# Three-part products cut by part and rescheduled: one wait per half, low weights last, identity loaded apart

## Chip, cores and metric

The kernel runs on the 8 cores of one Trainium2 chip. Two cores share a sequence of 1024 rows: each owns 512 rows (four tiles of 128), and the second core of a pair also computes the 512 rows ahead of its own, as a prefix. The first core gets zeros there, so all eight do the same work: eight tiles of stage 1. The metric is the device time of the slowest core in microseconds (us).

## The reference

Three residual blocks over x of shape (4, 1024, 512), all in float32:

```python
x = x + 0.5 * ffn(layernorm(x))      # x@W.T + b, plus a top-2 of 8 LoRA (rank 16) update with softmax gates
x = x + attn(layernorm(x))           # rms, q k v, w = exp(rms(k)), y = sigmoid(rms(q)) * cumsum(w*v)/cumsum(w)
                                     # then x + (u * silu(g)) @ w_out.T with u, g = y @ w_swiglu.T
x = x + 0.5 * ffn(layernorm(x))
```

The cumulative sums run over the sequence.

## The kernel before

Every float32 product is made of three passes of TensorE over operands that are split in a high and a low half: high times high (hh), high tokens times low weights (hl), low tokens times high weights (lh). ScalarE makes each high half (a copy that rounds), and VectorE or GpSimd makes the low half (source minus high), so a low half always comes after its high half. `mm3` (L404) issues the three passes for each of the four 128-row slices `kt` of the contraction.

The program has three stages. Stage 1 (L74 to L104) takes tiles 0 to 7 through the first ffn and through q, k, v; tiles 4 to 7 are the core's own. Stage 2 is the SwiGLU in passes of one 128-wide slice f. Stage 3, the tail, is the second ffn on the four own tiles; part of it lies under the last passes (the UNDER tables, keyed by pass). There is no planner at run time: every engine walks a list of `name:tile` entries written out by hand, in that order, and semaphores do the rest. An entry that waits holds everything behind it on its engine.

The entries, by engine. TensorE (PE): `T1`, `T2` transpose the normed tile; `AG` multiplies it by the LoRA A and gate weights (272 columns for the high tokens, 136 for the low); `WAa`, `WAb` are the two halves over kt of x@W.T; `TG` transposes the gated LoRA rows, `WB` multiplies them by LoRA B into the same accumulator; `K`, `V`, `Q` are products; `TPW`, `TPV`, `TW`, `TWV`, `TE` transpose sums, w, w*v and exp. VectorE (DVE): `st` statistics, `T1lo`, `T2lo`, `TGlo` low halves of what PE transposed, `choice` and `gating` the top-2 (six small instructions each), `x1` the residual, `wv`, `carry`, `scanw`, `scanv`, `den`, `recip`, `ymul`, `ylo` the cumulative sums and y, `lo:i` the low half of weight piece i, `rla`, `rlb`, `rlc` low halves of the first SwiGLU records. ScalarE (ACT): `norm`, `hi:i`, `T1hi`, `T2hi`, `TGhi`, `ex`, `ksq`, `kexp`, `qsq`, `qexp`, `yhi`, `rh`. GpSimd (POOL): `rstd`, `resid`, `lo:i`, `kscale`, `accw`, `accv`, `ylo`. SyncE (SP) issues all DMAs: `x:n` a tile of 256 KB, `piece:i` the resident weights in ten pieces, up to 512 KB each, through four staging buffers; a piece waits until its buffer's last piece is split. Piece 0 holds the A and gate weights, 1 and 2 the two halves of W, 3 LoRA B, 4 and 5 K, 6 and 7 V, 8 and 9 Q.

Before, the first tile's products wait for the low half of their piece (`res_wait`), and every product waits for the low half of its tokens:

```python
b, (hi, lo) = ag_bank(k, n), xt(k, n)
pe.wait_ge(S[f"xt_lo{SET[k]}"], n + 1)
```

`choice:1` cannot overwrite `gated` before `TG:0` is done (L788). Tile 0's `choice` also waits for `const` (identity, ones, iota) and for the gate bias. In stage 2 the last own tile's columns of the first two passes are multiplied last (`LATE_TOKS`, L567 to L574): PE waits there for `last_ylo` from `yloa:7` and `ylob:7`.

Of the kernel before, what the change touches and what calls it, by code (L numbers as in the profile page):

```python
# [154 lines left out]
def build_program(nc, x, resident, stream, bias, gate_bias, consts, out):  # L155
    with ExitStack() as ctx:
# [257 lines left out]
        def pe_from_x(pe, k, n, acc, o, kts=range(KT), stop=True):  # L414

            hi, lo = xt(k, n)
            for kt in kts:
                a, b = o + kt * D, o + (kt + 1) * D
                cols = slice(kt * P, (kt + 1) * P)
                last = mm3(pe, acc, hi[:, cols], lo[:, cols], res_hi[:, a:b], res_lo[:, a:b],  # L420
                           kt == 0, stop and kt == KT - 1)
            return last
# [7 lines left out]
        def pe_lora_a(pe, k, n):  # L430

            b, (hi, lo) = ag_bank(k, n), xt(k, n)
            pe.wait_ge(S[f"xt_lo{SET[k]}"], n + 1)
            for kt in range(KT):
                w, cols = slice(O_AG + kt * AG, O_AG + (kt + 1) * AG), slice(kt * P, (kt + 1) * P)
                if kt == KT - 1:
                    pe.matmul(b[:, 0:AG], lo[:, cols], res_hi[:, w], start=False, stop=False)
                last = pe.matmul(b[:, 0:2 * AG].rearrange("p (h a) -> p h a", h=2), hi[:, cols], res[:, :, w],
                                 start=kt == 0, stop=kt == KT - 1)
                if kt < KT - 1:  # L440
                    pe.matmul(b[:, 0:AG], lo[:, cols], res_hi[:, w], start=False, stop=False)
# [6 lines left out]
        def pe_lora_b(pe, k, n):  # L448
            pe.wait_ge(S[f"gt_lo{SET[k]}"], n + 1)
            mm3(pe, w_bank(k, n)[:, :], gt_hi[k][:, :], gt_lo[k][:, :], res_hi[:, O_B:O_K], res_lo[:, O_B:O_K],  # L450
                False, True).then_inc(S[f"wb_done{SET[k]}"], 1)

        def pe_stage1(pe, name, n):
# [1 line left out]
            if name == "T1":
                pe_transpose_norm(pe, 1, n)
            elif name == "AG":
                if n > 1:
                    pe.wait_ge(S["gated1"], n if n > 2 else 1)
                if m > 2:  # L460
                    pe.wait_ge(S["cumwv_ready"], m - 2)
                if n == 0:
                    res_wait(pe, O_W)
                pe_lora_a(pe, 1, n)
            elif name == "WAa":
# [2 lines left out]
                if n == 0:
                    res_wait(pe, O_W + HALF)
                pe.wait_ge(S["xt_lo1"], n + 1)  # L470
                pe_from_x(pe, 1, n, w_bank(1, n)[:, :], O_W, range(KT // 2))
            elif name == "WAb":
                if n == 0:
                    res_wait(pe, O_B)
                pe_from_x(pe, 1, n, w_bank(1, n)[:, :], O_W, range(KT // 2, KT), stop=False)
            elif name == "TG":
                if m > 1:
                    pe.wait_ge(S["cumw_ready"], m - 1)
                pe_lora_t(pe, 1, n)
            elif name == "WB":  # L480
                if n == 0:
                    res_wait(pe, O_K)
                pe_lora_b(pe, 1, n)
            elif name == "T2":
                pe_transpose_norm(pe, 2, n)
            elif name == "K":
                if n == 0:
                    res_wait(pe, O_V)
                pe.wait_ge(S["xt_lo2"], n + 1)
# [694 lines left out]
```

## Time and profile before

| what | value |
|---|---|
| time, median of 3 runs | 283.08 us (282.88 to 283.22) |
| the profiled execution | 282.75 us, span of its slowest core 280.9 us |
| cores | 278.9 to 280.9 us |
| PE busy | 270.9 us, 96% of the span |
| DVE, ACT, POOL busy | 179.9, 107.4, 80.4 us |

The profile has the slowest core, core 5. A span runs from a core's first to its last instruction; the time of the execution holds 1.85 us beside it. A busy PE is counted from modelled ends of matmuls. Rows of the timeline give start, duration, engine, line, operation, tiles, and in brackets the idle time of the engine just before and what ended it.

### The profile page before, as it was taken

The page shows a single profiled execution, that of the slowest core. Times are in us where ns is not written, and L with a number is a line of the kernel's source. Part 1 is how long each engine was busy: PE and PEld are TensorE (multiplying, and loading weights), DVE is VectorE, ACT ScalarE, POOL GpSimd, SP SyncE. Part 2 cuts the span into 40 slices and gives each one's busy share as a digit, 9 for nine tenths or more (in the row PEclk, how much of TensorE's full clock was granted, in tenths as well). Part 3 has the DMA queues.
Part 4 walks back from the last instruction along what each step waited for, and adds up shares of the span by engine and source line. Part 5 has one row for each costly group of instructions (what it writes and reads, how often), then busy time and mean ns, then how long its engine had stood idle before and what let it go on. Part 6 is the DMA issues. An engine that isn't in the chain of part 4 may idle for free.

```text
span 280.9 us, 4195 instructions; the slowest of 8 cores (278.9 to 280.9 us)
## 1 busy us (share of the span) xinstructions
PE 270.9 (96%) x1452; PEld 231.8 (83%) x1452; DVE 179.9 (64%) x436; ACT 107.4 (38%) x208; POOL 80.4 (29%) x138
## 2 busy tenths in 40 slices
PE   5798999989999999999999999999999999999995
PEld 5676888778888887899888888888899999999883
DVE  2558875555599999997755344455456635775583
ACT  2545664155664245514533333233335411222020
POOL 4667688866434355410000000000000001400320
PEclk9579999999999999999999999999999999999999
DMA  6964510150004200001442133333135000000021
GB/s 166 284 202 121 187 39 3 53 208 0 3 0 128 96 2 0 0 5 38 145 156 63 53 111 112 112 112 95 46 122 186 2 0 3 0 2 0 0 77 75
DMA packets 5924, 21.13 MB, mean 75 GB/s; under 512 B 784, under 2 KB 912, under 8 KB 5904
## 3 DMA queue, kind: packets, MB, share of 16 engines
q1 hardware_dynamic: 5904, 20.87, 23.0%
q8 instruction: 12, 0.20, 0.3%
q14 instruction: 8, 0.07, 0.1%
HBM read 19.82 MB, written 1.05 MB: 74 GB/s over the span
## 4 chain that ended last, share of the span: by engine, by line
PE 81%; DVE 6%; POOL 5%; issue 3%; DMA 2%; ACT 1%; SPq 0%; POOLq 0%; DVEq 0%; ACTq 0%
PE bank_o L405 9%; PE bank_o L407 9%; PE bank_o L406 9%; PE bank_u L405 5%; PE bank_u L407 5%; PE bank_u L406 5%; PE side_b L407 4%; PE side_b L405 4%; PE side_b L406 4%; PE bank_g L405 3%; PE bank_g L406 3%; PE bank_g L407 3%; PE side_a L405 3%; PE side_a L407 3%; PE side_a L406 3%
## 5 line engine op out<-in xcount | busy, mean ns | idle before, releaser
L980 POOL TENSOR_SCALAR ve<-mv 128x1 f32<-128x1 f32 x4 | 0.8, 190 | 138.4 <-DVE mv L766 138.3
L747 DVE TENSOR_TENSOR res<-raw,res 128x512 fp32r<-128x512 f32 (+2 forms) x34 | 24.3, 741 | 3.4 <-ACT res L611 2.8
L611 ACT ACTIVATE h_hi<-hid 128x256 fp32r<-128x256 f32 (+1 forms) x22 | 11.3, 515 | 38.0 <-DVE hid L939 38.0
L611 ACT ACTIVATE res<-raw 128x512 fp32r<-128x512 f32 (+2 forms) x36 | 23.3, 682 | 2.2 <-DMA raw<-resident 2.2
L747 DVE TENSOR_TENSOR h_lo<-hid,h_hi 128x256 fp32r<-128x256 f32 (+1 forms) x22 | 12.0, 546 | 12.8 <-ACT h_hi L611 12.8
L933 DVE SCALAR_TENSOR_TENSOR hid<-hid,bank_g 128x256 f32<-128x256 f32 (+1 forms) x14 | 7.2, 514 | 18.7 <-ACT hid L725 18.6
L646 ACT ACTIVATE norm<-x,shift,rs 128x512 f32<-128x512 f32 x16 | 13.0, 811 | 14.6 <-POOL shift L1000 14.6
L405 PE MATMUL bank_o<-res,xt_hi 128*128 128x512 f32 x40 | 16.9, 423 | 1.0 <-DVE xt_lo L747 1.0
L407 PE MATMUL bank_o<-res,xt_lo 128*128 128x512 f32 x40 | 16.2, 404 | 0.0
L406 PE MATMUL bank_o<-res,xt_hi 128*128 128x512 f32 x40 | 16.1, 402 | 0.0
L933 DVE SCALAR_TENSOR_TENSOR hid<-hid,side_a 128x512 f32<-128x512 f32 (+1 forms) x8 | 4.7, 587 | 17.8 <-ACT hid L725 17.6
L405 PE MATMUL bank_o<-res,h_hi 128*128 128x512 f32 x40 | 15.8, 394 | 0.0
L407 PE MATMUL bank_o<-res,h_lo 128*128 128x512 f32 x40 | 15.7, 392 | 0.0
L406 PE MATMUL bank_o<-res,h_hi 128*128 128x512 f32 x40 | 15.6, 390 | 0.0
L725 ACT ACTIVATE hid<-bank_g 128x256 f32<-128x256 f32 (+1 forms) x14 | 6.4, 460 | 23.4 <-PE bank_g L407 23.4
L764 DVE BATCH_NORM_STATS2 bn<-x 128x6 f32<-128x512 f32 x16 | 11.0, 690 | 4.0 <-DMA x<-x_rows 3.7
L405 PE MATMUL bank_u<-res,xt_hi 128*128 128x512 f32 x32 | 13.0, 406 | 0.1
L405 PE MATMUL side_b<-res,xt_hi 128*128 128x512 f32 x32 | 12.8, 400 | 0.0
L686 ACT ACTIVATE w_tok<-bank_u 128x512 f32<-128x512 f32 x8 | 4.8, 597 | 20.8 <-PE bank_u L407 17.5
L407 PE MATMUL bank_u<-res,xt_lo 128*128 128x512 f32 x32 | 12.5, 392 | 0.0
L407 PE MATMUL side_b<-res,xt_lo 128*128 128x512 f32 x32 | 12.5, 392 | 0.0
L406 PE MATMUL bank_u<-res,xt_hi 128*128 128x512 f32 x32 | 12.5, 389 | 0.0
(292 smaller groups left out, 867.7 us busy)
## 6 DMA issues: line engine op xcount, KB each, us to landing
raw<-stream SPq DMA_DIRECT2D x16, 768.0 KB, 4.7
raw<-resident SPq DMA_DIRECT2D x5, 512.0 KB, 5.1
x<-x_rows SPq DMA_DIRECT2D x8, 256.0 KB, 3.7
skip<-resident SPq DMA_DIRECT2D x2, 512.0 KB, 7.0
out_rows<-skip SPq DMA_DIRECT2D x4, 256.0 KB, 2.0
body_tok<-resident SPq DMA_DIRECT2D x1, 512.0 KB, 6.6
raw<-resident SPq DMA_DIRECT2D x1, 272.0 KB, 5.5
half_bias<-bias SPq DMA_DIRECT2D x1, 256.0 KB, 6.0
```

Of the source, the lines that this page charges most:

```text
L405: pe.matmul(acc, st_hi, mv_hi, start=start, stop=False)
L406: pe.matmul(acc, st_hi, mv_lo, start=False, stop=False)
L407: return pe.matmul(acc, st_lo, mv_hi, start=False, stop=stop)
L611: act.activation(dst, src, ACT.Copy).then_inc(S[ready], 1)
L646: act.activation(norm[k][:, :], rows, ACT.Identity, bias=shift_of[k][n % 2][:, :], scale=rs_of[k][n % 2][:, k - 1:k]).then_inc(S[f"norm{k} ...
L686: act.activation(w_tok[:, :], K_BANK[:, :], ACT.Square, accum_out=qk_sum["k"][:, :])\
L725: act.activation(hid[:, toks], hidden_banks(p)[0][:, toks], ACT.Tanh, scale=0.5)\
L747: dve.tensor_tensor(lo, src, f32(hi), ALU.subtract).then_inc(S[ready], 1)
L764: o(dve.bn_stats(bn6[:, :], rows))
L933: dve.scalar_tensor_tensor(out=hid[:, toks], in0=hid[:, toks], scalar=1.0, in1=gate[:, toks], op0=ALU.add, op1=ALU.mult).then_inc(S["gate_ ...
L980: o(pool.tensor_scalar(ve[:, 0:1], mv[:, 1:2], LN_EPS, 1.0, ALU.add, ALU.mult))
```

## The change

Each product becomes up to three entries, hh, hl and lh, of four matmuls each (`Whh:2`), halved again by kt in the first tiles (`Whha`, `Whhb`). `hh` waits for the high tokens, `lh` for the low tokens, and in tile 0 (tile 4 for Q) hh waits for the high half of its weight piece and hl for its low half. `LOW_WEIGHTS_LAST` names the products whose hl part ends the sum; elsewhere lh ends it. `AG` becomes `AGh` and `AGl`, `WB` becomes `WBh` and `WBl`. The identity is loaded by a DMA of its own, ahead of piece 0; the rest of `const`, the gate bias and the bias move behind piece 2. All stage-1 and tail lists and the UNDER tables are written anew. The arithmetic is that of before, in another order of additions.

```diff
+LOW_WEIGHTS_LAST = {"W": (0, 1), "K": (0,), "V": (0,), "Q": (PRE,)}
 PE_STAGE1 = (
-    "T1:0 T1:1 AG:0 AG:1 T1:2 WAa:0 TG:0 WAa:1 WAb:0 WB:0 TG:1 WAb:1 WAa:2 WB:1 T2:0 AG:2 WAb:2 T1:3 K:0  "
...
-    "WAa:6 WAb:6 TWV:4 K:5 TE:4 AG:7 WB:6 V:5 TW:5 Q:5 T2:6 TG:7 WAa:7 WAb:7 WB:7 TE:5 TWV:5 K:6 Q:6 TW:6  "
-    "T2:7 V:6 TE:6 K:7 TWV:6 Q:7 TW:7 V:7 TE:7 early_gate:0 TWV:7 early_up:0 early_up:1 early_gate:1")
+    "T1:0 T1:1 AGh:0 AGh:1 AGl:0 AGl:1 Whha:0 T1:2 Whhb:0 Whh:1 TG:0 Wlha:0 Wlhb:0 Wlh:1 Whla:0 Whlb:0 TG:1  "
+    "WBh:0 WBl:0 Whl:1 WBh:1 Whh:2 AGh:2 WBl:1 AGl:2 Whl:2 T2:0 Wlh:2 Khha:0 Khhb:0 TG:2 Klha:0 Klhb:0  "
...
+    "Whl:6 TE:4 Wlh:6 WBh:6 WBl:6 AGh:7 AGl:7 TW:5 Whh:7 Qhh:5 Qhl:5 Qlh:5 Whl:7 T2:6 TG:7 Vhh:5 Vhl:5 Vlh:5  "
+    "Wlh:7 WBh:7 WBl:7 TE:5 TWV:5 Khh:6 Qhh:6 Khl:6 Klh:6 Qhl:6 Qlh:6 Vhh:6 Vhl:6 Vlh:6 TW:6 T2:7 TWV:6 TE:6  "
+    "Khh:7 Khl:7 Klh:7 Qhh:7 Qhl:7 Qlh:7 Vhh:7 Vhl:7 TW:7 Vlh:7 TE:7 early_gate:0 TWV:7 early_up:0  "
+    "early_up:1 early_gate:1")
 DVE_STAGE1 = (
-    "st1:0 st1:1 lo:0 T1lo:0 st1:2 T1lo:1 choice:0 lo:1 gating:0 choice:1 gating:1 TGlo:0 x1:0 st2:0 T1lo:2  "
...
-    "st2:5 gating:6 scanw:4 rla:0 T1lo:7 wv:4 T2lo:5 rlb:0 rlc:0 rla:1 TGlo:6 scanv:4 rlb:1 rlc:1 den:4  "
-    "choice:7 x1:6 st2:6 gating:7 scanw:5 recipa:4 recipb:4 TGlo:7 wv:5 T2lo:6 x1:7 st2:7 scanv:5 den:5  "
-    "recipa:5 recipb:5 scanw:6 T2lo:7 wv:6 den:6 recipa:6 recipb:6 scanv:6 ymul:6 scanw:7 wv:7 den:7  "
-    "recipa:7 scanv:7 ymula:7 recipb:7 ymulb:7 yloa:7 ylob:7")
+    "st1:0 st1:1 st1:2 lo:0 T1lo:0 T1lo:1 lo:1 choice:0 gating:0 choice:1 TGlo:0 gating:1 x1:0 st2:0 TGlo:1  "
...
+    "recipa:4 recipb:4 wv:5 TGlo:7 T2lo:6 rlb:0 rlc:0 x1:7 scanv:5 st2:7 den:5 rla:1 recipa:5 recipb:5 wv:6  "
+    "scanw:6 den:6 T2lo:7 scanv:6 recipa:6 recipb:6 ymul:6 rlb:1 scanw:7 wv:7 den:7 recipa:7 recipb:7  "
+    "scanv:7 ymula:7 ymulb:7 rlc:1 yloa:7 ylob:7")
 ACT_STAGE1 = (
-    "norm1:0 hi:0 norm1:1 T1hi:0 T1hi:1 hi:1 norm1:2 ex:0 hi:2 hi:3 ex:1 TGhi:0 hi:4 TGhi:1 T1hi:2 hi:5  "
+    "norm1:0 hi:0 norm1:1 T1hi:0 T1hi:1 hi:1 norm1:2 hi:2 ex:0 hi:3 ex:1 TGhi:0 TGhi:1 T1hi:2 hi:4 hi:5  "
 POOL_STAGE1 = (
-    "resid1:2 rstd1:4 accw:0 accv:0 rstd2:2 rstd1:5 kscale:1 accw:1 resid1:3 resid1:4 resid1:5 lo:8 rstd1:6  "
-    "rstd2:3 kscale:2 accv:1 resid1:6 accw:2 accv:2 kscale:3 rstd2:4 accw:3 rstd1:7 accv:3 skipab:4 kscale:4  "
+    "kscale:0 rstd1:4 accw:0 rstd2:2 resid1:3 rstd1:5 rstd1:6 kscale:1 accv:0 rstd2:3 resid1:4 rstd1:7  "
+    "resid1:5 accw:1 resid1:6 kscale:2 rstd2:4 skipab:4 lo:8 accv:1 accw:2 kscale:3 accv:2 accw:3 accv:3  "
 SP_STAGE1 = (
-    "x:0 x:1 const:0 piece:0 bias:0 x:2 gbias:0 piece:1 piece:2 piece:3 piece:4 x:3 piece:5 piece:6 piece:7  "
-    "x:4 x:5 piece:8 piece:9 x:6 x:7 rec:0 rec:1")
+    "x:0 x:1 ident:0 piece:0 x:2 piece:1 piece:2 gbias:0 const:0 bias:0 piece:3 piece:4 piece:5 x:3 piece:6  "
+    "piece:7 x:4 x:5 x:6 piece:8 piece:9 x:7 rec:0 rec:1")
 PE_UNDER = {17: "T:0",
-            18: "AG:0 T:1",
+            18: "T:1 AGh:0 AGl:0",
...
-            21: "WAa:0 TG:1"}
+            21: "Whh:0 TG:1"}
 PE_TAIL = (
-    "WAa:1 WAb:0 WAb:1 T:2 WB:0 WB:1 T:3 AG:2 WAa:2 AG:3 WAa:3 TG:2 WAb:2 TG:3 WB:2 WAb:3 WB:3")
+    "Whh:1 Whl:0 Wlh:0 Whl:1 WBh:0 WBl:0 T:2 Wlh:1 Whh:2 T:3 AGh:2 Whl:2 AGl:2 AGh:3 AGl:3 WBh:1 WBl:1 Whh:3  "
+    "Whl:3 TG:2 Wlh:2 TG:3 WBh:2 WBl:2 Wlh:3 WBh:3 WBl:3")
 DVE_TAIL = (
-    "TGlo:1 x2:2 st:2 x2:3 norm:2 st:3 norm:3 Tlo:2 x3:0 x3:1 Tlo:3 choice:2 gating:2 choice:3 gating:3  "
-    "TGlo:2 x3:2 TGlo:3 x3:3")
+    "x2:2 x2:3 st:2 st:3 norm:2 norm:3 x3:0 Tlo:2 Tlo:3 TGlo:1 choice:2 gating:2 choice:3 gating:3 TGlo:2  "
+    "x3:1 x3:2 TGlo:3 x3:3")
...
+                sp.dma_start(const[:, P:CONST], consts[:, P:CONST]).then_inc(S["const_loaded"], 16)
+            elif name == "ident":
+                sp.dma_start(ident, consts[:, 0:P]).then_inc(S["ident_loaded"], 16)
...
+        def pe_product(pe, k, n, acc, o, kind, kts=range(KT), stop=False):
+            tok, weight = KIND[kind]
+            part = xt(k, n)[tok]
             for kt in kts:
+                last = pe.matmul(acc, part[:, kt * P:(kt + 1) * P], res[:, weight, o + kt * D:o + (kt + 1) * D],
+                                 start=kind == "hh" and kt == 0, stop=stop and kt == KT - 1)
             return last
...
+                if kind == "hh":
+                    pe.wait_ge(S[f"xt_hi{k}"], n + 1)
+                elif kind == "lh":
+                    pe.wait_ge(S[f"xt_lo{k}"], n + 1)
```

## Rows read from the trace of the kernel before

**Rows 1.** The page: busy time by engine, and shares of the chain.
```profile
PE 270.9 (96%) x1452; PEld 231.8 (83%) x1452; DVE 179.9 (64%) x436; ACT 107.4 (38%) x208; POOL 80.4 (29%) x138
PE 81%; DVE 6%; POOL 5%; issue 3%; DMA 2%; ACT 1%; SPq 0%; POOLq 0%; DVEq 0%; ACTq 0%
```

**Rows 2.** PE's timeline in stage 1.
```profile
9.07 1.12 PE L411 MATMUL side_b<-const,norm 128*128 128x128 f32 x4 [1.32 <-ACT norm L646]
...
10.37 0.57 PE L438 MATMUL bank_o<-res,xt_hi 128*128 128x272 f32 x1 [0.18 <-DVE xt_lo L747]
...
15.03 0.79 PE L405 MATMUL bank_o<-res,xt_hi 128*128 128x512 f32 x1
...
24.18 0.47 PE L405 MATMUL bank_o<-res,xt_hi 128*128 128x512 f32 x1 [0.96 <-DVE xt_lo L747]
...
30.08 0.39 PE L406 MATMUL bank_u<-res,xt_hi 128*128 128x512 f32 x1
30.31 0.39 PE L407 MATMUL bank_u<-res,xt_lo 128*128 128x512 f32 x1
...
57.24 0.66 PE L411 MATMUL bank_g<-const,norm 128*128 128x128 f32 x4 [1.17 <-ACT norm L646]
```

**Rows 3.** Stretches of core 5: busy by engine (count), granted clock, DMA.
```profile
10.00:15.00 5.00, 4.82 (x21) 4.30 (x20) 3.77 (x14) 3.18 (x5) 3.15 (x5) 0.50 0.91 285
15.00:20.00 5.00, 5.00 (x18) 3.95 (x17) 2.66 (x18) 2.07 (x5) 3.61 (x2) 0.69 0.60 156
...
80.00:85.00 5.00, 5.00 (x26) 4.05 (x26) 4.93 (x11) 2.16 (x5) 2.04 (x7) 1.00 0.00 0
```

**Rows 4.** The same of core 0, the shortest.
```profile
15.00:20.00 5.00, 5.00 (x24) 3.90 (x23) 2.89 (x17) 1.55 (x4) 4.49 (x3) 1.00 0.79 230
```

**Rows 5.** SP's timeline: the issue of x:2.
```profile
3.04 0.43 SPq L370 DMA_DIRECT2D x<-x_rows  x1
```

**Rows 6.** DMA issues at 3.0 to 3.5: KB, us to landing.
```profile
x<-x_rows SPq DMA_DIRECT2D x1, 256.0 KB, 6.0
```

**Rows 7.** DVE's timeline at the start: lo:0 and st1:2.
```profile
8.35 0.72 DVE L747 TENSOR_TENSOR res<-raw,res 128x544 fp32r<-128x544 f32 x1 [2.79 <-ACT res L611]
...
10.14 0.68 DVE L764 BATCH_NORM_STATS2 bn<-x 128x6 f32<-128x512 f32 x1
10.93 0.18 DVE L766 BATCH_NORM_AGGREGATE mv<-bn 128x2 f32<-128x6 f32 x1
```

**Rows 8.** POOL's timeline: lo:8, and ylo:6.
```profile
50.82 2.41 POOL L1069 TENSOR_TENSOR res<-raw,res 128x1024 fp32r<-128x1024 f32 x1
...
119.29 1.29 POOL L1063 TENSOR_TENSOR y_lo<-body_tok,y_hi 128x512 fp32r<-128x512 f32 x1 [0.15 <-issue]
```

**Rows 9.** DVE's groups by form: one rla, rlb or rlc.
```profile
L747 DVE TENSOR_TENSOR rec_lo<-raw,rec_hi 128x512 fp32r<-128x512 f32 x18 | 11.8, 685 | 0.4
```

**Rows 10.** DVE's timeline: TGlo:7, three carry copies, ylob:7.
```profile
98.75 0.23 DVE L747 TENSOR_TENSOR gt_lo<-bank_o,gt_hi 128x128 fp32r<-128x128 f32 x1
...
109.44 0.63 DVE L828 COPY carry_w<-body_tok 128x4 f32<-128x4 f32 x1
...
116.93 0.17 DVE L828 COPY carry_wv<-body_tok 128x4 f32<-128x4 f32 x1
...
119.36 1.25 DVE L828 COPY carry_w<-body_tok 128x4 f32<-128x4 f32 x1
...
128.40 0.42 DVE L747 TENSOR_TENSOR y_lo<-w_acc,y_hi 128x256 fp32r<-128x256 f32 x1
```

**Rows 11.** PE's timeline: the late columns' second half.
```profile
130.16 0.28 PE L405 MATMUL bank_g<-y_hi,rec_hi 128*128 128x128 f32 x1
```

**Rows 12.** PE's timeline in the tail: TG:3.
```profile
274.62 0.27 PE L446 MATMUL bank_u<-const,gated 128*128 128x128 f32 x1
```

**Rows 13.** DVE's timeline in the tail: choice:2, end of gating:3.
```profile
270.00 0.16 DVE L786 TENSOR_TENSOR lg<-bank_g,gbias 128x8 f32<-128x8 f32 x1
...
274.13 0.35 DVE L816 SCALAR_TENSOR_TENSOR gated<-gated,grec,bank_u 128x128 f32<-128x128 f32 x1
```

More of the change, by code:

```diff
@@ L412, in pe_transpose4, with last_kind @@
             return last
[L414 to L416 removed]
+        KIND = {"hh": (0, 0), "hl": (0, 1), "lh": (1, 0)}
+        def last_kind(matrix, n):
+            return "hl" if n in LOW_WEIGHTS_LAST[matrix] else "lh"
+        def pe_product(pe, k, n, acc, o, kind, kts=range(KT), stop=False):
+            tok, weight = KIND[kind]
+            part = xt(k, n)[tok]
             for kt in kts:
[L418 to L421, printed above, removed]
+                last = pe.matmul(acc, part[:, kt * P:(kt + 1) * P], res[:, weight, o + kt * D:o + (kt + 1) * D],
+                                 start=kind == "hh" and kt == 0, stop=stop and kt == KT - 1)
             return last
@@ L428, in pe_transpose_norm, with ag_cols, pe_lora_a_hi, pe_lora_a_lo @@
             pe_transpose4(pe, t_bank(k, n), norm[k]).then_inc(S[f"t_done{SET[k]}"], 1)
-        def pe_lora_a(pe, k, n):
-            b, (hi, lo) = ag_bank(k, n), xt(k, n)
+        def ag_cols(kt):
+            return slice(O_AG + kt * AG, O_AG + (kt + 1) * AG), slice(kt * P, (kt + 1) * P)
+        def pe_lora_a_hi(pe, k, n):
+            b, hi = ag_bank(k, n), xt(k, n)[0]
+            pe.wait_ge(S[f"xt_hi{SET[k]}"], n + 1)
+            for kt in range(KT):
+                w, cols = ag_cols(kt)
+                pe.matmul(b[:, 0:2 * AG].rearrange("p (h a) -> p h a", h=2), hi[:, cols], res[:, :, w],
+                          start=kt == 0, stop=False)
+        def pe_lora_a_lo(pe, k, n):
+            b, lo = ag_bank(k, n), xt(k, n)[1]
             pe.wait_ge(S[f"xt_lo{SET[k]}"], n + 1)
             for kt in range(KT):
[L435 to L441, printed above, removed]
+                w, cols = ag_cols(kt)
+                last = pe.matmul(b[:, 0:AG], lo[:, cols], res_hi[:, w], start=False, stop=kt == KT - 1)
             last.then_inc(S[f"ag_done{SET[k]}"], 1)
@@ L446, in pe_lora_t, with pe_lora_b @@
             pe.transpose(TG_BANK[k][:, 0:P], gated[k][:, :], ident).then_inc(S[f"tg_done{SET[k]}"], 1)
[L448 to L453, printed above, removed]
-            m = n - PRE
[L455 to L465, printed above, removed]
+        def pe_lora_b(pe, k, n, part):
+            acc = w_bank(k, n)[:, :]
+            if part == 0:
+                pe.wait_ge(S[f"gt_hi{SET[k]}"], n + 1)
+                pe.matmul(acc, gt_hi[k][:, :], res_hi[:, O_B:O_K], start=False, stop=False)
+                pe.matmul(acc, gt_hi[k][:, :], res_lo[:, O_B:O_K], start=False, stop=False)
+            else:
+                pe.wait_ge(S[f"gt_lo{SET[k]}"], n + 1)
+                pe.matmul(acc, gt_lo[k][:, :], res_hi[:, O_B:O_K], start=False, stop=True)\
+                    .then_inc(S[f"wb_done{SET[k]}"], 1)
@@ L466, in pe_stage1, with pe_bank_free @@
+        def pe_bank_free(pe, matrix, n):
+            m = n - PRE
+            if matrix == "W":
                 if n > 1:
                     pe.wait_ge(S["x1_ready"], n - 1 if n <= PRE else n)
[L468 to L489, printed above, removed]
+            elif matrix == "K":
@@ L501, in pe_stage1 @@
                     pe.wait_ge(S["carry_order"], 1)
-                pe_from_x(pe, 2, n, V_BANK[:, :], O_V).then_inc(S["v_done"], 1)
-            elif name == "Q":
-                if m == 0:
-                    res_wait(pe, RES)
+            elif matrix == "Q":
                 if m > 0:
                     pe.wait_ge(S["eq_ready"], m)
-                pe_from_x(pe, 2, n, Q_BANK[:, :], O_Q).then_inc(S["q_done"], 1)
+        def pe_stage1(pe, name, n):
+            m = n - PRE
+            if name == "T1":
+                pe_transpose_norm(pe, 1, n)
+            elif name == "AGh":
+                if n > 1:
+                    pe.wait_ge(S["gated1"], n if n > 2 else 1)
+                if m > 2:
+                    pe.wait_ge(S["cumwv_ready"], m - 2)
+                if n == 0:
+                    pe.wait_ge(S["res_hi_ready"], 1)
+                    piece_lo_wait(pe, 0)
+                pe_lora_a_hi(pe, 1, n)
+            elif name == "AGl":
+                pe_lora_a_lo(pe, 1, n)
+            elif name[0] in "WKVQ" and name[1:3] in KIND:
+                matrix, kind, half = name[0], name[1:3], name[3:]
+                kts = {"": range(KT), "a": range(KT // 2), "b": range(KT // 2, KT)}[half]
+                if kind == "hh" and half in ("", "a"):
+                    pe_bank_free(pe, matrix, n)
+                if n == 0 or n == PRE and matrix == "Q":
+                    piece = {"W": 1, "K": 4, "V": 6, "Q": 8}[matrix] + (half == "b")
+                    if kind == "hh":
+                        pe.wait_ge(S["res_hi_ready"], piece + 1)
+                    elif kind == "hl":
+                        piece_lo_wait(pe, piece)
+                k = 1 if matrix == "W" else 2
+                if kind == "hh":
+                    pe.wait_ge(S[f"xt_hi{k}"], n + 1)
+                elif kind == "lh":
+                    pe.wait_ge(S[f"xt_lo{k}"], n + 1)
+                o = {"W": O_W, "K": O_K, "V": O_V, "Q": O_Q}[matrix]
+                acc = {"W": w_bank(1, n), "K": K_BANK, "V": V_BANK, "Q": Q_BANK}[matrix]
+                final = kind == last_kind(matrix, n) and half in ("", "b") and matrix != "W"
+                last = pe_product(pe, k, n, acc[:, :], o, kind, kts, final)
+                if final:
+                    last.then_inc(S[{"K": "k_done", "V": "v_done", "Q": "q_done"}[matrix]], 1)
+            elif name == "TG":
+                if m > 1:
+                    pe.wait_ge(S["cumw_ready"], m - 1)
+                pe_lora_t(pe, 1, n)
+            elif name == "WBh":
+                if n == 0:
+                    pe.wait_ge(S["res_hi_ready"], 4)
+                    piece_lo_wait(pe, 3)
+                pe_lora_b(pe, 1, n, 0)
+            elif name == "WBl":
+                pe_lora_b(pe, 1, n, 1)
+            elif name == "T2":
+                pe_transpose_norm(pe, 2, n)
@@ L596, in pe_stage3 @@
                 pe_transpose_norm(pe, k, TILES + t)
-            elif name == "AG":
-                pe_lora_a(pe, k, TILES + t)
-            elif name == "WAa":
-                pe.wait_ge(S["x2_ready"], t + 1)
-                pe_from_x(pe, k, TILES + t, w_bank(k, TILES + t)[:, :], O_W, range(KT // 2))
-            elif name == "WAb":
-                pe_from_x(pe, k, TILES + t, w_bank(k, TILES + t)[:, :], O_W, range(KT // 2, KT), stop=False)
+            elif name == "AGh":
+                pe.wait_ge(S["xt_lo1"], TILES + t + 1)
+                pe_lora_a_hi(pe, k, TILES + t)
+            elif name == "AGl":
+                pe_lora_a_lo(pe, k, TILES + t)
+            elif name[0] == "W" and name[1:3] in KIND:
+                kind = name[1:3]
+                if kind == "hh":
+                    pe.wait_ge(S["x2_ready"], t + 1)
+                    pe.wait_ge(S["xt_hi1"], TILES + t + 1)
+                elif kind == "lh":
+                    pe.wait_ge(S["xt_lo1"], TILES + t + 1)
+                pe_product(pe, k, TILES + t, w_bank(k, TILES + t)[:, :], O_W, kind)
             elif name == "TG":
                 pe_lora_t(pe, k, TILES + t)
-            elif name == "WB":
-                pe_lora_b(pe, k, TILES + t)
+            elif name == "WBh":
+                pe_lora_b(pe, k, TILES + t, 0)
+            elif name == "WBl":
+                pe_lora_b(pe, k, TILES + t, 1)
         def act_hi(act, dst, src, ready):
```

28 lines of the change are left out of this document (12 added, 16 removed), and 32 rows, old and new, of tables (ACT_STAGE1, DVE_STAGE1, PE_STAGE1, POOL_STAGE1).

## The prediction

> **What bounds the kernel now.** I read the page first, for the engine that is full and for the chain of work that ended last [rows 1]: PE is busy for 270.9 of 280.9 us and holds 81% of the chain. The edit leaves PE's work as it is. It cuts 1452 matmuls into other groups; each already has a weight load of its own (1452 loads [rows 1]), so taking hh and hl apart, which share their tokens, adds none. Two matmuls of 512 columns start 0.23 us apart [rows 2], before and after. So only PE's idle time, its clock, and what follows its last matmul can give or lose anything, and I read these next.
>
> PE's timeline shows where it stood still early on: 1.32 us ahead of `T1:1`, 0.96 us ahead of `WAa:2`, which waited for the low half of tile 2, and 1.17 us ahead of `T2:3`, which waited for a norm [rows 2]. The stretches show the rest: in 10 to 20 us the granted clock is 0.50 and then 0.69, so PE ran at its lower level, 1.2 GHz, until about 18 us [rows 3]. On core 0 it was at 1.00 from 15 us on [rows 4], and that core's span is 2 us shorter. Last, DVE: late in stage 1 it is nearly full, 4.93 of 5 us in 80 to 85 [rows 3]. A lead that PE wins early reaches stage 2 only if DVE keeps pace.
>
> **The change, part by part.** I walked the new lists entry by entry: each starts when the entry ahead of it on its engine is done and what its waits name is there, with the durations of the profiled execution. "Lead" is how much earlier than before PE has done the same set of work.
>
> *The start.* `AG:0` started at 10.37 us, after T1lo:0 [rows 2]. `AGh:0` needs only the high tokens, but also the low half of piece 0, `lo:0`. That was made at 8.35 [rows 7]; now `st1:2` stands ahead of it on DVE, and so does x:2's DMA. x:2 landed at 3.04 + 6.0 = 9.0 us [rows 5, 6], with the 256 KB of the bias ahead of it, which now moves behind. I take 8.2 for the landing, most of one such transfer earlier; `st1:2` takes 0.9 us to the next entry (10.14 to past 10.93) and `lo:0` 0.72 [rows 7], so AGh:0 starts near 9.9: a gain of 0.5. Bounds: if x:2 still lands at 9.0 it starts at 10.7, a loss of 0.3; if x:2 never matters, `T1:1` sets it and the gain is 0.7. `Whha:0`, which needs only the high half of piece 1, can start when the AG parts end, near 13.6, where `WAa:0` started at 15.03 behind `T1:2` and a low half [rows 2]. But PE was not idle in that time, so this only moves work forward, and I cost it at nothing.
>
> *The constants.* Gate bias and the rest of `const` now land behind piece 2; `choice:0` waits for them, and behind it on DVE stand `gating:0`, `choice:1`, `x1:0`. I put the landing at 13.5 us. `TG:0` needs gated:0, 2.5 us after choice:0 starts, and PE reaches it at 17.9, so a landing up to 15.3 is hidden by W's matmuls. `ex:0` now stands behind `hi:2` on ACT, with the same cover. Cost nothing; without the cover each us late is a us of PE.
>
> *The wait at WAa:2.* The walk of PE from 13.6, ends of entries: Whha:0 14.5, T1:2 15.4, Whhb:0 16.2, Whh:1 17.9 (so far at 1.2 GHz), TG:0, then by 0.23 each Wlha and Wlhb:0 18.9, Wlh:1 19.8, Whla and Whlb:0 20.7, TG:1 21.0, WBh and WBl:0 21.7, Whl:1 22.6, WBh:1 23.1. `Whh:2`, which wants only the high half of tile 2, comes then; that half is made behind WBl:0, by 22.5. Before, PE got there at 23.2 too, with two matmuls less done, and stood until 24.18 [rows 2]. The 0.96 us go; if the high half is late, less, at worst none.
>
> *The wait at T2:3.* It was GpSimd's doing: `lo:8` ran for 2.41 us at 50.82 [rows 8], ahead of rstd1:6 and `rstd2:3`. The new list puts lo:8 behind `rstd2:4`; st2:3 ends at 47.2 in the walk, accv:0 at 48.1, rstd2:3 at 49.5, norm2:3 at 50.3. From 23.1 PE has 106 matmuls (24.3), four AG (4.0) and seven transposed tiles (3.1) until T2:3: 54.6 or later. The 1.17 us go.
>
> *New waits.* More entries with a wait each: `TG:1` finds gating:1 0.2 us late (choice:1 still waits for TG:0), `Vhh:3` finds wv:2 0.2 us late because accv:1 now comes behind lo:8, and `WBh:7` stands 0.2 us for its gt_hi. `Klh:7` waits for T2lo:7 as K:7 did. Together 0.6; bounds 0, if each is early, and 1.5.
>
> *Stage 1's end.* Lead: 0.5 + 0.96 + 1.17 - 0.6 = 2.0 us. DVE must follow. The late columns' second half begins at 130.16 [rows 11] and `ylob:7` ended at 128.40 + 0.42 = 128.82 [rows 10]: cover of 1.3 us. The new DVE list leaves five of the six record lows behind TGlo:7 (all were done by then before): 5 x 0.6, as back to back each takes a little under its 0.685 [rows 9], so 3.0 us more in the closing run, against a TGlo:7 that the walk ends at 97.0 instead of 98.9 [rows 10], and wv:5 already done (0.7). Counted by the old run of 29.9 us from there to ylob:7, the new end is 97.0 + 29.9 + 3.0 - 0.7 = 129.2. But that run held two carry copies of 0.63 and 1.25 us where a third took 0.17, and the long one ended with GpSimd's `ylo:6` (119.36 + 1.25 = 120.61; 119.29 + 1.29 = 120.58 [rows 8, 10]). In the walk no copy meets GpSimd: 1.5 us less, and 0.6 of short gaps close, which gives 127.1. PE wants ylob:7 at 130.16 - 2.0 = 128.2. I take the walk, since it follows the new places, so the 2.0 us stand; the other count leaves 130.2 - 129.3 = 0.9.
>
> The Trainium skill ("SBUF — State Buffer", Who interferes with whom) says that a DVE copy and a GpSimd instruction take one shared pair of ports by turns, each for the whole instruction, the loser blocked; the two ends just compared agree. By that rule the copies of the last two scans could both be held again, some 2.2 us.
>
> *The tail.* Same matmuls, but `AGl:2` now stands behind `Whl:2`, so it ends near 270.6 in the old time frame, where AG:2 ended before choice:2 started at 270.00 [rows 13]. Gating:3 ended 4.48 us after that start, at 274.48 [rows 13], and TG:3 went at 274.62 [rows 12]. Now choice:2 starts at 270.65, gating:3 ends at 275.13, and PE, which reaches TG:3 at 275.05, stands 0.2 us. Loss 0.2; bounds 0 and 0.6. In the UNDER tables `T:1` moves ahead of `AGh:0`: Tlo:0 now follows norm:1 and lands about when AGh:0 wants it, 0 to 0.1, taken as nothing.
>
> *The sum.* -2.0 + 0.2 = -1.8 us. The profiled execution took 282.75 us (span 280.9 and 1.85 around it), 0.33 under the median of 283.08. Its 280.95 becomes **281.3** against the median.
>
> **The rivals.**
>
> *A, as above*, faster: 281.3. Best, with no new wait and 0.7 at the start, the gain is 2.8 and the time 280.3; with no gain at the start and new waits of 1.0 it is 0.9 and 282.2.
>
> *B, the closing run of DVE is the bound.* The lead is real and lost at the late columns. For it: DVE's 4.93 of 5, and the 3.0 us put into its last stretch. Against: 1.3 us of cover. Lead of 0.9 at stage 2, tail -0.2: 282.4; with another held copy of 1.1 us, 283.5.
>
> *C, slower: PE's clock comes back later.* Place: after T1:1, where AGh:0 may stand for lo:0 behind x:2. A stretch at 1.2 GHz costs half of its length; on core 5 it ends at 18 us, on core 0 before 15 [rows 3, 4]. From a return at 18 + 2 x 1.8 = 21.6 us the gain is gone; one at 23.5 gives 281.3 + 2.75 = 284.0. Against: PE worked almost without a break from 10.37 on and still got it back only at 18, so a slightly earlier start should not worsen that. The Trainium skill ("TensorE: Matmul & The Clock Gate", What's actually happening) says that the low clock is the default and that sustained work releases it, at a point that shifts from run to run; that two cores here differ by 3 us agrees.
>
> *D, the parts start no earlier.* x:2 delays lo:0 fully and Whh:2 stands for its high half as WAa:2 did for the low one; only T2:3's 1.17 us go, less new waits 0.6 and tail 0.2: 282.7.
>
> **How the numbers follow.** What a measurement of this kernel can tell from no change is about 0.2%, 0.57 us. A has 0.66, B 0.12, C 0.10, D 0.12. A is faster; of B and D, whose times straddle 282.5, a third is faster and most of the rest within; C is slower. Faster 0.72, same 0.17, slower 0.11. The predicted time is A's, whose own range is 280.3 to 282.2; with B and D and a clock that returns somewhat sooner the range is 279.9 to 283.3.
>
> **What the profile would show.** Right: AGh:0 near 9.9, no idle ahead of Whh:2 nor of T2:3, TE:7 some 2 us earlier than before, no idle of PE at the late columns, a short one ahead of TG:3. B: PE idle at the late columns with DVE as releaser. C: granted clock under 1 past 20 us. D: AGh:0 at or after 10.4, PE idle ahead of Whh:2. The prediction is wrong if the waits of tiles 4 to 7, where DVE is full, open gaps of PE that the walk doesn't have, or if the returns of the clock shift.

## The result: 6.85% slower, by a fall of the clock at 69 us

The changed kernel took 302.64 us (median of four, 302.35 to 302.72) against 283.15 (282.88 to 283.88) beside it: 1.0685, 95% interval 1.0651 to 1.0719. The prediction of 281.3 us was wrong.

Five executions among all told of here, two of them of the kernel before, took 312 to 316 us with all four cores of one die at a mean clock of 0.81 to 0.93, and are left out of the counts of falls below.

The page of the changed kernel shows PE's busy time, the granted clock in 40 slices and the chain; it answers to [rows 1]:

```profile
PE 290.6 (97%) x1452; PEld 250.6 (83%) x1452; DVE 180.0 (60%) x436; ACT 106.9 (36%) x208; POOL 80.3 (27%) x138
...
PEclk9699999998888888888888888888888999999999
...
PE 84%; POOL 9%; issue 2%; DMA 2%; DVE 1%; ACT 1%; SPq 0%; POOLq 0%; DVEq 0%
```

The same 1452 matmuls took PE 290.6 us instead of 270.9, and the other engines as long as before: it is not more work but slower work. The list of cores shows whose:

```profile
core 0: 299.8 us, clock 0.888
core 1: 299.9 us, clock 0.888
core 2: 281.2 us, clock 0.988
core 3: 282.2 us, clock 0.982
core 4: 299.1 us, clock 0.900
core 5: 299.2 us, clock 0.900
core 6: 300.5 us, clock 0.887
core 7: 300.1 us, clock 0.886
```

Cores go by neighbouring pairs: three pairs at 299 to 300.5 us, one at 281 to 282, near the 280.9 of before. In the five executions recorded the slow pairs were three, two, two, three and one, other ones each time. One is enough to set the time. Of 99 counted executions of the kernel before, beside all runs here, none had such a pair. Below, such a drop of a pair is called a fall.

The stretches of core 0 (us, then busy time and count of PE, PEld, DVE, ACT, POOL, granted clock, DMA share, GB/s) show when:

```profile
65.00:70.00 5.00, 4.86 (x21) 3.98 (x22) 1.56 (x4) 3.44 (x7) 3.80 (x6) 1.00 0.79 279
70.00:80.00 10.00, 10.00 (x50) 8.64 (x49) 4.88 (x20) 3.28 (x8) 4.95 (x10) 0.81 0.01 2
...
150.00:200.00 50.00, 50.00 (x193) 41.59 (x192) 21.27 (x34) 15.11 (x28) 0.00 (x0) 0.81 0.24 79
...
225.00:230.00 5.00, 5.00 (x29) 4.47 (x28) 2.26 (x5) 1.05 (x4) 0.00 (x0) 0.84 0.47 157
230.00:235.00 5.00, 5.00 (x39) 4.75 (x39) 3.59 (x7) 3.14 (x8) 0.00 (x0) 1.00 0.35 100
```

The same stretch on core 2, of the pair that did not fall:

```profile
70.00:80.00 10.00, 10.00 (x55) 8.47 (x54) 5.28 (x21) 3.67 (x8) 4.99 (x10) 1.00 0.01 2
```

On core 0 the granted clock is 0.81 from 70 us to 229, between the two levels of [rows 3] (0.50 is 1.2 GHz, 1.00 is 2.4), and each half microsecond in it reads 0.81 too. It fell at 68.9 to 70.0 us on every slow core and came back 159 to 160.5 us later, while PE worked on without a break. In 70 to 80 us core 0 had 50 matmuls under way, core 2 55. From its first AGh:0 to its last matmul, with the early time at 1.2 GHz taken off, core 0 took 283.7 us and core 2 265.1: the fall costs 18.7 us.

PE's timeline of core 0 answers to [rows 2] and shows what PE did before:

```profile
9.98 1.25 PE L454 MATMUL bank_o<-res,xt_hi 128*128 128x272 f32 x4 [0.72 <-ACT xt_hi L659]
...
22.08 1.09 PE L435 MATMUL bank_o<-res,xt_hi 128*128 128x512 f32 x4
...
37.58 0.66 PE L421 MATMUL bank_o<-const,norm 128*128 128x128 f32 x4 [0.85 <-ACT norm L694]
...
55.30 0.60 PE L421 MATMUL bank_g<-const,norm 128*128 128x128 f32 x4
...
65.14 2.13 PE L435 MATMUL side_b<-res,xt_hi 128*128 128x512 f32 x8 [1.28 <-DVE wv_tok L929]
...
102.72 0.43 PE L473 MATMUL bank_o<-res,gt_hi 128*128 128x512 f32 x1
102.98 0.43 PE L474 MATMUL bank_o<-res,gt_hi 128*128 128x512 f32 x1
```

The stops ahead of `Whh:2` (22.08) and `T2:3` (55.30) are gone. Two new ones came: 0.85 us ahead of `T1:4`, and 1.23 to 1.28 us ahead of `Vhh:3` on all eight cores. On the six slow cores the clock fell 4.1 to 4.9 us after that second one ended; cores 2 and 3 had the same stop and did not fall. (In the fall two matmuls of 512 columns start 0.26 us apart, against 0.23.) POOL's timeline of core 0 shows whence the second stop came, with DVE's behind it:

```profile
59.66 2.40 POOL L1117 TENSOR_TENSOR res<-raw,res 128x1024 fp32r<-128x1024 f32 x1
62.02 2.25 POOL L1104 TENSOR_TENSOR wv_acc<-wv_acc,wv_tok 128x512 f32<-128x512 f32 x1
64.24 1.26 POOL L1099 TENSOR_TENSOR w_acc<-w_acc,w_tok 128x512 f32<-128x512 f32 x1
```

```profile
60.86 2.28 DVE L795 TENSOR_TENSOR res<-raw,res 128x1024 fp32r<-128x1024 f32 x1
64.40 0.69 DVE L929 TENSOR_TENSOR wv_tok<-w_tok,side_b 128x512 f32<-128x512 f32 x1 [1.26 <-POOL wv_acc L1104]
```

`wv:2` waits for `accv:1`, which stands behind `lo:8` (2.40 us) and itself took 2.25 us beside DVE's `lo:9`; the like `accw:2` behind it took 1.26.

### The profile page after: what moved, and what is told of

Same layout as the page of the kernel before. It is cut to its first block, busy times and chain, and to the rows that moved or that the text cites. A ratio compares the mean times of both kernels' runs of the same rounds, so it can differ in the third digit from the quotient of the medians.

```text
span 300.5 us, 4213 instructions; the slowest of 8 cores (281.2 to 300.5 us)
## 1 busy us (share of the span) xinstructions
PE 290.6 (97%) x1452; PEld 250.6 (83%) x1452; DVE 180.0 (60%) x436; ACT 106.9 (36%) x208; POOL 80.3 (27%) x138
## 4 chain that ended last, share of the span: by engine, by line
PE 84%; POOL 9%; issue 2%; DMA 2%; DVE 1%; ACT 1%; SPq 0%; POOLq 0%; DVEq 0%
PE bank_o L435 7%; PE side_b L435 6%; PE bank_o L415 5%; PE bank_o L416 5%; PE bank_o L417 5%; PE bank_u L435 5%; PE side_a L435 5%; PE bank_u L417 3%; PE bank_g L417 3%; PE bank_u L415 3%; PE bank_g L416 3%; PE bank_g L415 3%; PE bank_u L416 3%; PE bank_o L421 3%; PE side_a L416 2%
## 5 line engine op out<-in xcount | busy, mean ns | idle before, releaser
L435 PE MATMUL bank_o<-res,xt_hi 128*128 128x512 f32 x80 | 23.3, 416 | 0.0
L435 PE MATMUL side_b<-res,xt_hi 128*128 128x512 f32 x64 | 18.2, 421 | 1.3 <-DVE wv_tok L929 1.3
L435 PE MATMUL bank_u<-res,xt_hi 128*128 128x512 f32 x64 | 18.7, 421 | 0.0
L435 PEld LDWEIGHTS bank_o<-res,xt_hi 128*128 128x128 f32 x80 | 15.2, 199 | 3.0 <-issue 0.3
L981 DVE SCALAR_TENSOR_TENSOR hid<-hid,side_a 128x512 f32<-128x512 f32 (+1 forms) x8 | 4.7, 588 | 21.3 <-ACT hid L773 21.1
L415 PE MATMUL bank_o<-res,h_hi 128*128 128x512 f32 x40 | 16.8, 419 | 0.0
L417 PE MATMUL bank_o<-res,h_lo 128*128 128x512 f32 x40 | 16.7, 417 | 0.0
L416 PE MATMUL bank_o<-res,h_hi 128*128 128x512 f32 x40 | 16.7, 416 | 0.0
L435 PEld LDWEIGHTS side_b<-res,xt_hi 128*128 128x128 f32 x64 | 12.6, 204 | 3.9 <-DVE wv_tok L929 1.5
L435 PEld LDWEIGHTS bank_u<-res,xt_hi 128*128 128x128 f32 x64 | 12.4, 202 | 2.7 <-issue 0.4
L435 PE MATMUL side_a<-res,xt_hi 128*128 128x512 f32 x48 | 14.1, 423 | 0.0
L773 ACT ACTIVATE hid<-side_a 128x512 f32<-128x512 f32 (+1 forms) x8 | 4.2, 519 | 22.8 <-PE side_a L417 22.5
```

The source lines that it names most:

```text
L415: pe.matmul(acc, st_hi, mv_hi, start=start, stop=False)
L416: pe.matmul(acc, st_hi, mv_lo, start=False, stop=False)
L417: return pe.matmul(acc, st_lo, mv_hi, start=False, stop=stop)
L435: last = pe.matmul(acc, part[:, kt * P:(kt + 1) * P], res[:, weight, o + kt * D:o + (kt + 1) * D], start=kind == "hh" and kt == 0, stop=st ...
L773: act.activation(hid[:, toks], hidden_banks(p)[0][:, toks], ACT.Tanh, scale=0.5)\
L981: dve.scalar_tensor_tensor(out=hid[:, toks], in0=hid[:, toks], scalar=1.0, in1=gate[:, toks], op0=ALU.add, op1=ALU.mult).then_inc(S["gate_ ...
```

## The experiments

There are five groups of runs, each on one chip and beside the kernel before. The last column counts executions with at least one fallen pair, of those counted, and in brackets the fallen pairs, of all pairs. Most executions have no profile; there a fall is read from a pair's mean clock of 0.89 to 0.90 and its span of 296 to 301 us. Medians are over all executions. Long stop is the changed kernel with the wait for wv:2 also ahead of T2:4.

| group | kernel | median us | falls |
|---|---|---|---|
| 1 | accv:1 first; lo:9 later; a wait that came to nothing; long stop | 283.94; 282.92; 282.63; 284.61 | none of 10, 10, 10, 5 |
| 2 | changed; before + stop; V:3 by turns; records later | 284.11; 284.7; 283.86; 283.65 | none of 9, 4, 6, 10 |
| 3 | identity alone; two places mended; changed | 282.74; 282.14; 300.7 | 0 of 12; 1 of 10 (1 of 40); 4 of 6 (9 of 24) |
| 4 | changed; stop filled; before + stop; long stop | 301.38; 284.14; 285.23; 302.13 | 5 of 9 (10 of 36); 0 of 11; 0 of 6; 7 of 7 (14 of 28) |
| 5 | long stop; long stop, records later; long stop, V:3 by turns | 284.49; 284.12; 301.18 | 0 of 5; 0 of 6; 5 of 8 (5 of 32) |

The kernel before took 282.65 to 282.90 us in these groups. Group 2 ran on the chip of group 1, and there the changed kernel itself did not fall: so neither group tells anything of the fall. They show what the change is worth without it.

**accv:1 first.** `- skipab:4 lo:8 accv:1 accw:2` `+ skipab:4 accv:1 lo:8 accw:2` (POOL)

> The changed kernel with two neighbours exchanged in POOL's stage-1 list: accv:1 ahead of lo:8, so that wv:2 and with it Vhh:3 no longer wait behind the 2.40 us split. Stop theory (the fall of the granted clock to 0.81 at 69 us is set off by TensorE's stop of 1.2 us ahead of Vhh:3): no stop there over 0.4 us, no core at 0.81 in any execution, the slowest core near 281 to 282 us. Pass-order theory (four passes of one kind in a row are what the clock is not granted for, stop or no stop): falls to 0.81 stay on at least one pair of cores, and the time stays near 302 us. Side effect that either allows: Q waits for piece 8 by up to 1 us.

283.94 us, 1.0042 (1.0026 to 1.0058). The stop ahead of Vhh:3 went and came back behind it; PE's timeline:

```profile
65.89 1.10 PE L435 MATMUL side_b<-res,xt_lo 128*128 128x512 f32 x4
68.09 1.16 PE L435 MATMUL bank_u<-res,xt_hi 128*128 128x512 f32 x4 [1.10 <-ACT xt_hi L659]
```

**lo:9 behind wv:2.** `- lo:9 wv:2 T2lo:4` `+ wv:2 lo:9 T2lo:4` (DVE)

> The changed kernel with DVE's lo:9 moved behind wv:2. In the trace accv:1 takes 2.25 us beside lo:9 against 1.29 alone, so the stop ahead of Vhh:3 should shrink by about 0.96 us, from 1.23 to about 0.3 us, and not vanish. Stop theory: if the length of the stop matters, no core at 0.81 and about 281 to 282 us; if any stop at this place is enough, 302 us as before. Pass-order theory: 302 us.

282.92 us, 0.9999 (0.9984 to 1.0014). POOL's `accv:1`, now without lo:9 beside it, and `accw:2`:

```profile
61.29 1.29 POOL L1104 TENSOR_TENSOR wv_acc<-wv_acc,wv_tok 128x512 f32<-128x512 f32 x1
62.54 1.27 POOL L1099 TENSOR_TENSOR w_acc<-w_acc,w_tok 128x512 f32<-128x512 f32 x1
```

It takes 1.29 us, lo:9 1.57 instead of 2.28, and the stop is 0.26. So 0.96 of the 1.25 us was the two engines running side by side. The Trainium skill ("SBUF — State Buffer", Who interferes with whom) says that a DVE instruction with two SBUF inputs contends with a GpSimd one that reads SBUF; this trace agrees, 2.25 and 2.28 us together against 1.29 and 1.57 nearly apart.

**Before, with a stop.** `+ if n == 3: pe.wait_ge(S["rstd2"], 4)` at V, then with 5 and `- V:3 T2:4 WAb:5` `+ V:3 WAb:5 T2:4`

> The kernel before, with one wait added and nothing else: V:3 also waits for the fourth rstd2, which by the trace of before ends some 1.3 us after TensorE gets to V:3 at 64.4 us. TensorE then stops for about 1.2 to 1.5 us and resumes with 128x512 matmuls, in before's order of passes. Stop theory: the clock falls to 0.81 some 4 to 5 us after the resume on at least one pair of cores, and the time goes to some 300 to 304 us. Pass-order theory: no fall, 283 to 285 us (the stop alone).

No stop came: the fourth `rstd2` had ended some 9 us before TensorE got there. The next has the right count:

> The kernel before with two edits: V:3 also waits for the fifth rstd2 (the wait of the earlier trial was for the fourth, which had long come), and T2:4 stands behind WAb:5 instead of ahead of it. TensorE then stops some 1.3 to 1.6 us ahead of V:3 at 64.4 us and resumes with 18 matmuls of 128x512 and no transpose among them, in before's order of passes (the three kinds by turns); no transfer is under way there. Hard-resume theory (a stop of over 1 us, then full-size matmuls at once): falls to 0.81 on at least one pair in most executions, about 300 us. Pass-order theory (it needs the new order of passes behind the stop): no fall, 284 to 285 us.

284.7 us, 1.0065 (1.0041 to 1.0088), no fall, as the changed kernel beside it had none. The stops cost about their length here: 1.43 and a later one of 0.35 us gave 1.8. (The same kernel in group 4 lost 2.4.)

**The changed kernel again**, and two of its parts taken out on that chip. V:3 by turns replaces its three parts by one loop over kt with hh, hl, lh inside; records later adds `+ sp.wait_ge(S["wv_ready"], 4)` ahead of rec:0 and rec:1.

> The changed kernel itself, unedited, on the chip and beside the kernels of this group. If the fall to 0.81 belongs to the kernel: about 302 us, one to three pairs of neighbouring cores at a mean clock near 0.89 in each execution, the others near 0.99. If it belonged to the chip that the first runs were made on: about 282 to 283 us and no core under 0.98.

> The changed kernel with V:3 alone in before's order of passes: for each quarter the three kinds by turns, all twelve matmuls where Vhh:3 stood. The stop of 1.2 us ahead of it and the number of matmuls behind it stay. Hard-resume theory: still 302 us. Pass-order theory (four matmuls in a row on the same half of the weights): no fall or a rarer one, 281 to 284 us.

> The changed kernel with the first two record transfers held back until the fourth wv, so that none of their 1.5 MB moves between 62 and 69 us, where every core's fall lies. Stop and passes stay. Hard-resume theory: still 302 us. If it takes the transfers beside the resume (they ran at 200 to 420 GB/s there): no fall, 281 to 284 us.

284.11 us, 1.0025 (1.0003 to 1.0047), for the changed kernel; 1.0028 and 1.0036 for the others. With no fall in the changed kernel, the two others tell nothing of what brings it.

**The identity alone, and two places mended.** Before with the `ident` DMA and `- x:1 const:0 piece:0 bias:0 x:2` `+ x:1 ident:0 piece:0 bias:0 x:2 const:0`; the changed kernel with lo:9 behind wv:2 and, on POOL, `- rstd2:1 resid1:2 kscale:0 rstd1:4` `+ rstd2:1 rstd1:4 resid1:2 kscale:0`.

> The kernel before with one part of the change alone: the identity's 64 KB go in a transfer of their own and TensorE's first transposes wait for that one; DVE's first choice waits for the rest; all lists stay, with the rest of the constants three places later. Theory that the start's gain is real and carries to the end: AGh:0's counterpart starts 0.3 to 0.6 us earlier, at about 9.9 us as a mean over the cores instead of 10.4, and the time falls by as much, to about 282.4 against 282.8. Rival: x:2 is 0.1 to 0.3 us later for the extra transfer and the gain is gone by WAa:2, whose stop of 0.97 us grows by it: same as before within 0.1 us.

> The changed kernel with two places of its lists changed: DVE's lo:9 behind wv:2 (as in the second run, which cut the stop ahead of Vhh:3 from 1.23 to 0.25 us), and POOL's rstd1:4 ahead of resid1:2 and kscale:0, behind which norm1:4 and so T1:4 came late, with a stop of 0.84 us at 37 us. Theory that TensorE's stops add one for one to the end: 0.8 us under the second run, about 282.1 against 282.8 of the kernel before; no stop over 0.4 us behind 11 us. Rival: x1:2 or w_tok:0 come late for it and TensorE stops elsewhere for as long: 282.9.

> The changed kernel, unedited, once more beside these. On the chip of the second group it ran at 284.1 us without the fall of the clock to 0.81 at 69 us which every execution of the first result had on one to three pairs of cores. If the fall is a matter of the chip or the hour and not of the kernel alone: 284 us where no fall comes, 302 us where it comes; the two other kernels of this group then tell whether a kernel without the stop ahead of Vhh:3 has it too.

The identity alone: 1.0005 (0.9990 to 1.0021), nothing; AG:0 started at 10.22 us as a mean over the cores, against 10.36 in the profile of before. The mended kernel: 282.14 us, 0.9971 (0.9956 to 0.9985) over its executions without a fall, the only one here that beats both, by 0.29% of the kernel before. Its PE has no stop ahead of T1:4 and one of 0.28 ahead of Vhh:3:

```profile
35.50 0.60 PE L421 MATMUL bank_o<-const,norm 128*128 128x128 f32 x4
...
62.42 2.13 PE L435 MATMUL side_b<-res,xt_hi 128*128 128x512 f32 x8 [0.28 <-DVE wv_tok L929]
```

On this chip the changed kernel fell again, in four of six executions; the mended one once in ten (299.79 us, one pair). That execution was not profiled, so when it fell is not known; but the profile of another execution has a stop of 0.28 us there, not of 1.2.

**The stop filled, and given to the old order.** `+ for _ in range(5): pe.matmul(side_a[:, :], xt(2, n)[0][:, 0:P], res_hi[:, O_V:O_V + D], start=True, stop=True)` ahead of the wait of Vhh:3; long stop: `+ if n == 4: pe.wait_ge(S["wv_ready"], 3)` at T2. The long stop ran in group 1 too, where it took 284.61 us, 1.0065 (1.0043 to 1.0088), without a fall; its two expectations stand in that order.

> The changed kernel, unedited, as the measure for this group: 300 to 302 us with falls to 0.81 from 69 us on one to four pairs in most executions where the chip grants no more, as in the first result and the third group; 284 us without, as in the second group. Only in the first case do the other three runs of the group tell anything of the fall.

> The changed kernel with five more 128x512 matmuls ahead of Vhh:3, of its own operands into a bank that nothing uses there (an addition to the work, not to the result): they take 1.15 us where TensorE stood still for 1.23, so Vhh:3 and all behind it start as before, and no list is changed. Stop theory: no falls or nearly none, 284 us. Pass-order theory (what the clock is not granted for is the work itself): falls as often as in the changed kernel or more often, since there is more work, 300 to 302 us.

> The kernel before with a stop of 1.43 us ahead of V:3 and 18 full-size matmuls behind it, as measured in the second group (284.7 us there, no fall). Stop theory: on a chip where the changed kernel falls, this one falls too, 300 to 303 us in a good part of its executions. Pass-order theory, or a theory that needs both: no fall, 284.7 us.

> The changed kernel with the wait for wv:2 placed in addition ahead of T2:4, which stands just in front of Vhh:3. TensorE stops as long or 0.4 us longer, but resumes with four 128x128 transposes (0.6 us) and then Vhh:3. Stop theory in its plain form (a stop of over 1 us here is enough): 302 us, as the changed kernel. Stop theory in its form that the step up to full-size matmuls matters: no fall, 281 to 283 us, as the stops ahead of transposes at 37 us in this kernel and at 56 us in the kernel before caused none. Pass-order theory: 302 us.

> The changed kernel with the wait for wv:2 also ahead of T2:4, so that TensorE stops 1.69 us and resumes with four transposes, as measured in the first group (284.6 us there, but the changed kernel was not beside it). Theory that the step from nothing to full-size matmuls counts: falls clearly rarer than in the changed kernel of this group. Theory that the stop counts, whatever follows: as often. Pass-order theory: as often.

On this chip the changed kernel fell, so the group tells something. PE's timeline with the stop filled, then that of before with its stop, then that of the long stop, each on core 0:

```profile
64.55 1.39 PE L520 MATMUL side_a<-res,xt_hi 128*128 128x512 f32 x5
66.05 2.12 PE L435 MATMUL side_b<-res,xt_hi 128*128 128x512 f32 x8
```

```profile
67.05 0.47 PE L405 MATMUL side_b<-res,xt_hi 128*128 128x512 f32 x1 [1.44 <-POOL shift L1002]
```

```profile
63.30 0.66 PE L421 MATMUL bank_g<-const,norm 128*128 128x128 f32 x4 [1.71 <-DVE wv_tok L931]
```

With five more matmuls in the stop and no list changed, no pair of 44 fell, where 10 of 36 did with the stop; made longer, 1.71 us, it brought falls in every execution, 14 of 28 pairs, though four transposes came first behind it. By executions these are 0 of 11, 5 of 9 and 7 of 7. So at this place it is the stop that brings most of the falls, and resuming with transposes does not prevent them. That every fall needs the stop is not shown, since the mended kernel fell once in ten with 0.28 us; nor that a longer stop brings more, since pairs of one execution are not independent and in group 5 the long stop fell in none of five. The stretch of the long stop's core 0:

```profile
69.00:80.00 11.00, 11.00 (x52) 9.36 (x52) 5.28 (x20) 4.39 (x10) 4.69 (x11) 0.81 0.01 2
```

The kernel before with 1.44 us fell on none of 24 pairs: the stop alone is not enough.

**What else it takes.**

> The changed kernel with the wait for wv:2 also ahead of T2:4 (a stop of 1.7 us), unedited from the fourth group, where every execution fell to 0.81 on one to four pairs: about 302 us again where the chip grants no more, 284.6 us where no fall comes (as in the first group). In the second case the other two runs tell nothing.

> The same with the first two record transfers held back until the fourth wv, so that none of their bytes move before some 69 us, when the fall has come. Theory that the stop needs the transfers behind it: no fall or clearly fewer pairs, 284 to 285 us. Theory that it needs the order of passes, or the other engines at that place: falls as often, about 302 us.

> The same with V:3's twelve matmuls in before's order (the three kinds by turns for each quarter), directly behind the stop's transposes. Theory that it needs four and eight matmuls of one kind in a row behind the stop: no fall or clearly fewer pairs, 284 to 285 us. Theory that it needs the transfers or the other engines: falls as often, about 302 us.

The long stop itself fell in none of its five executions, so the run without the transfers tells nothing. The one with V:3 in the old order fell in five of eight (1.69 us of stop in its profile), on the same chip: V:3's passes of one kind in a row are not what it takes. Why that one fell there and the long stop alone did not is open.

## Why the prediction was wrong, by its steps

**The failed steps** are two, and the second hangs on the first. The first is the term "`Vhh:3` finds wv:2 0.2 us late because accv:1 now comes behind lo:8". The place and the chain were right, the size was 1.23 to 1.28 us. A delay of 0.2 us fits an accv:1 of 1.29 us, as it runs alone: with lo:9 out of its way the stop was 0.25 to 0.32 us. In the new order it ran beside lo:9 and took 2.25. The prediction used the rule of the shared ports for the copies of the closing run and not here. The trace of before had the price; there, an add of GpSimd's beside another such split of DVE's took 2.27 us, while the two adds ahead of it took 2.5 us together:

```profile
48.59 2.27 POOL L1017 TENSOR_TENSOR x<-x,half_bias 128x512 f32<-128x512 f32 x1
48.26 1.46 DVE L747 TENSOR_TENSOR res<-raw,res 128x1024 fp32r<-128x1024 f32 x1
```

The second is the clock, which the sum put at nothing: rival C looked for it only at the start, after `T1:1`, where nothing changed. The fall at 69 us cost 18.7 of the 21.3 us between the predicted 281.3 and 302.64. That a stop of about 1.2 us at 64 us could do this was no case of the prediction; [rows 2] had stops of 0.96 and 1.17 us without such a fall. The runs show that filling the stop takes the falls away (0 of 11 executions against 5 of 9), but not that the stop is enough (the kernel before with 1.44 us: 0 of 6), and what else it takes stays open.

Without the fall the change is still no gain, where -1.8 us was predicted: 1.0025 and 1.0040 (1.0022 to 1.0058) in groups 2 and 4, that is +0.7 and +1.1 us. By terms, in us:

| term | predicted | measured |
|---|---|---|
| start | -0.5 | AGh:0 as a mean over the cores 10.40 us in the first result, 9.73, 10.08 and 9.88 in the other profiles; before 10.36: 0 to -0.6 |
| WAa:2, T2:3 | -2.13 | -2.13: no idle at either |
| new stops | +0.6 | +2.1: T1:4 0.85, Vhh:3 1.25, none shown at WBh:7 and TG:1 |
| PE's work | 0 | +1.0 |
| DVE's closing run | covered | covered: PE never idle at the late columns |
| tail | +0.2 | +0.3 |
| sum | -1.8 | +0.7 to +1.3, by the start; from the two ratios +0.7 and +1.1 |

*T1:4* was not seen: norm1:4 waited for `rstd1:4`, which the new list puts behind `resid1:2` and `kscale:0`. Moved ahead of them, the stop went.

*PE's work.* From AG:0 to the first column of SwiGLU's output, idle and early clock taken off, cores 0 to 2 of before give 118.65 us and those of the changed kernel 119.67 (start to next start, from PE's timeline; group 2). Of that the 512-column matmuls are +1.9, the AG parts -0.6. In part this is seen: the first product behind a transposition starts its successor 0.31 us later, not 0.23, and on core 0 at full clock 25 rows instead of 22 stand so. The rest lies in waits too short to show as idle time, and was not settled. "The edit leaves PE's work as it is" holds for the matmuls, not for their time.

*The tail* stopped where foreseen. PE's timeline of core 0 of the changed kernel in group 2:

```profile
274.42 1.18 PE L435 MATMUL bank_o<-res,xt_lo 128*128 128x512 f32 x4
275.58 0.33 PE L467 MATMUL bank_u<-const,gated 128*128 128x128 f32 x1
```

Four matmuls by 0.23 end their starts at 275.34; `TG:3` went 0.24 us later, behind gating:3, as the prediction had it (0.2). The +0.3 of the table is the time from SwiGLU's first output column to the last matmul, 143.2 us against 142.9.

## What to carry to other kernels

Cost a wait not by how long the late operation takes alone but by what runs beside it in the new order, above all GpSimd beside VectorE. In this kernel, on some chips, a stop of TensorE of 1.2 us brought a loss of 18.7 us: look at the granted clock over the whole span and at every core, and repeat the kernel itself in each group of runs, since another chip may not show it. Filling the stop with five spare matmuls cost nothing here (284.14 against 284.11, the median of the changed kernel's four executions of group 4 without a fall), and no execution fell; taking out most of it and the one at T1:4 by reordering was better still (282.14 in group 3, with one fall in ten).
